# Window attention: q and k rows stored as 64 rows a head, fewer and larger transfers a group of heads

### What is the reference?

```python
def heads(W):
    return (x @ W.T).reshape(B, S, NUM_HEADS, HEAD_DIM).transpose(0, 2, 1, 3)
q, k, v = (heads(Wq), heads(Wk), heads(Wv))
attn = jnp.einsum('bhqd,bhkd->bhqk', q, k) * SCALE
band = jnp.abs(idx[:, None] - idx[None, :]) <= WINDOW      # layer 0
attn = jnp.where(band[None, None], attn, -jnp.inf)
attn = jax.nn.softmax(attn, axis=-1)
out = jnp.einsum('bhqk,bhkd->bhqd', attn, v)
...
# layer 1: the same with a causal band of 128 keys, and beside it a linear attention
```

### What does the change do?

The stacks have 64 rows a head: after each 6 product rows there are 2 constant rows, zeros in q and ones in k. They are written to HBM once, in the stage of constants at the start (four transfers). Head pairs are now neighbours, so a group's q is one load of 128 partitions, and its k another. Three of the constant q rows take the maxima, with two transfers a group, and their landing is counted on two semaphores, one for even and one for odd groups; SyncE no longer waits for it. Matmuls contract over 64 rows. GpSimd copies a group's values with one instruction instead of two. The output weights are loaded in one transfer each.

```diff
@@ make_constants
+        pad = st.sb("pad", [P, 2, SEQ], BF16)
+        s_pad, s_pads = st.sem("pad_set"), st.sem("pads_stored")
...
+                sp.wait_ge(s_pad, 2)
+                for n, stack in enumerate(stacks):
+                    rows = stack.rearrange("b h (e k) n -> (b h) e k n", k=8)
+                    for k in (6, 7):
+                        sp.dma_start(rows[:, :, k, :], spread(pad[:, n, :], 8, 1)).then_inc(s_pads, 16)
                 sp.wait_ge(s_parts, 1)
                 for k in range(3):
                     sp.dma_start(C["bias_rows"][k:k + 1, :], parts[0:1, k, :]).then_inc(s_moved, 16)
                 sp.wait_ge(s_moved, 48)
+                sp.wait_ge(s_pads, 64)
...
             def _(pool):
+                pool.memset(pad[:, 0, :], 0.0).then_inc(s_pad, 1)
+                pool.memset(pad[:, 1, :], 1.0).then_inc(s_pad, 1)
...
-ROWS = 48
+ROWS = 64
@@ project
-                            rows = stack[bass.ds(c, 1), :, :, :].rearrange("a h (e k) n -> (a h e) k n", k=6)
+                            rows = stack[bass.ds(c, 1), :, :, :].rearrange("a h (e k) n -> (a h e) k n", k=8)
@@ window_attention
-                sp.sem_inc(s_mrow, 1)
-
                 def load(b, g):
                     for stack, dst in ((q_stack, qs), (k_stack, ks)):
-                        for hh in range(2):
-                            src = stack[bass.ds(b, 1), 8 * hh + 2 * g:8 * hh + 2 * g + 2, :, :]
-                            sp.dma_start(dst[64 * hh:64 * hh + ROWS, g, :, :],
-                                         src.rearrange("a h r n -> r (a h) n")).then_inc(s_load[g], 16)
+                        src = stack[bass.ds(b, 1), 4 * g:4 * g + 4, :, :]
+                        sp.dma_start(dst[:, g, :, :], src.rearrange("a (p hh) r n -> (hh r) (a p) n", hh=2)).then_inc(s_load[g], 16)
 
                 def max_rows(q, g):
 
                     sp.wait_ge(s_nrow, q + 1)
-                    for hl in range(4):
-                        hh, prl = hl // 2, hl % 2
-                        sp.dma_start(qs[64 * hh + ROWS:64 * hh + LIVE, g, prl, :],
-                                     nrow[12 * hl:12 * hl + 12, g % 2, :]).then_inc(s_mrow, 16)
-                    sp.wait_ge(s_mrow, 1 + q * 64 + 64)
                     sp.sem_inc(s_sp, 1)
+                    for hh in range(2):
+                        sp.dma_start(qs[64 * hh + 6:64 * hh + 6 + 17:8, g, :, :],
+                                     nrow[24 * hh:24 * hh + 24, g % 2, :]).then_inc(s_mrow[g % 2], 16)
...
-                            rows = slice(64 * hh, 64 * hh + LIVE)
+                            rows = slice(64 * hh, 64 * hh + 64)
```

More of the change, by code:

```diff
@@ L73, in spread, with make_constants @@
     return ap.unsqueeze(axis).broadcast_to(shape[:axis] + [n] + shape[axis:])
-def make_constants(nc, C, row_biases, loads):
+def make_constants(nc, C, row_biases, loads, stacks):
     n_bias = sum(n for _, n in row_biases)
@@ L1191, in _ @@
                     sp.wait_ge(s_out[v], 1 + 96 * (nb // 4))
[L1197 to L1201, removed]
 def window_attention(nc, C, name, q_stack, k_stack, v_all, causal, x=None, Wo=None, oT_all=None):
@@ L1209, in window_attention @@
     H = P // 2
-    LIVE = ROWS + 3
     if causal:
@@ L1264, in window_attention @@
         ks = st.sb("k_rows", [P, 4, 2, SEQ], BF16)
[L1265 to L1268, removed]
+        nmax = st.sb("minus_max", [P, 2, 2, 8])
+        nrest = st.sb("minus_max_rest", [P, 2, 2, 8])
+        nparts = st.sb("minus_max_parts", [P, 2, 2, 3, 8], BF16)
         nrow = st.sb("max_rows", [48, 2, P], BF16)
@@ L1276, in window_attention @@
         s_load = [st.sem(f"group{g}_landed") for g in range(4)]
-        s_ones, s_one_rows = st.sem("ones_set"), st.sem("one_rows_landed")
         s_p1, s_max, s_split = st.sem("scores1_ready"), st.sem("max_ready"), st.sem("max_split")
-        s_chain, s_nt, s_nrow, s_mrow = st.sem("split_chain"), st.sem("max_turned"), st.sem("max_rows_ready"), \
-            st.sem("max_rows_landed")
+        s_chain, s_nt, s_nrow = st.sem("split_chain"), st.sem("max_turned"), st.sem("max_rows_ready")
+        s_mrow = [st.sem(f"max_rows_landed_{n}") for n in ("even", "odd")]
         s_p2, s_exp, s_pv = st.sem("scores2_ready"), st.sem("weights_ready"), st.sem("weights_used")
@@ L1344, in _ @@
                     load(0, g)
[L1345 to L1348, removed]
                 max_rows(0, 0)
@@ L1353, in _ @@
             def _(pool):
-                pool.memset(ones[:, :], 1.0).then_inc(s_ones, 1)
                 pool.memset(vs[:, :, :, :, :], 0.0).then_inc(s_vz, 1)
                 def copy_values(b, g):
[L1359 to L1362, removed]
+                    pool.tensor_copy(vs[:, g, :, :, 0:VC],
+                                     v_all[:, bass.ds(b * 4, 4), 4 * g:4 * g + 4, :]).then_inc(s_v, 1)
                 def split(q, g):
@@ L1415, in pass1 @@
                     if n == 0:
-                        pe.wait_ge(s_load[g], b * 64 + 64)
+                        pe.wait_ge(s_load[g], b * 32 + 32)
                     pe.sem_inc(s_go, 1)
@@ L1420, in pass1 @@
                         for hh in range(2):
-                            rows = slice(64 * hh, 64 * hh + ROWS)
+                            rows = slice(64 * hh, 64 * hh + 64)
                             pe.matmul(ps[64 * h:64 * h + 64, 2 * pair + hh, at:at + k1 - k0],
@@ L1432, in pass2 @@
                     if n == 0:
-                        pe.wait_ge(s_mrow, 1 + q * 64 + 64)
-                        if isinstance(q, int) and q == 0:
-                            pe.wait_ge(s_one_rows, 32)
+                        pe.wait_ge(s_mrow[g % 2], (q - g % 2) * 16 + 32)
                     pe.sem_inc(s_go, 1)
@@ L1471, in values @@
                     if call == 0:
-                        pe.wait_ge(s_v, q * 2 + 2)
+                        pe.wait_ge(s_v, q + 1)
                         pe.wait_ge(s_sT, 1 + q)
@@ L1475, in values @@
                         for hl in range(4):
-                            hh, prl = hl // 2, hl % 2
+                            prl, hh = hl // 2, hl % 2
                             mm = pe.matmul(p_oT[32 * hl:32 * hl + 32, q0:q1], vs[:, g, k, hl, :],
@@ L1584, in rows @@
                     if not isinstance(q, int) or q >= 2:
-                        act.wait_ge(s_mrow, 1 + (q - 1) * 64)
+                        act.wait_ge(s_mrow[g % 2], (q - g % 2) * 16)
                     act.activation(nrow[:, g % 2, :], turn_bf, ACT.Copy).then_inc(s_nrow, 1)
@@ L1628, in maxima @@
                     dve.tensor_reduce(
-                        nmax[:, g % 2, prl:4:2, tiles],
+                        nmax[:, g % 2, :, 4 * prl:4 * prl + 4][:, :, tiles],
                         ps[:, 2 * pair:2 * pair + 2, 0:count * w].rearrange("p a (i w) -> p a i w", w=w),
@@ L1810, in load @@
                             src = stack[bass.ds(b, 1), 8 * hh + 2 * g:8 * hh + 2 * g + 2, :, :]
-                            sp.dma_start(dst[64 * hh:64 * hh + ROWS, g, hh if dst is ks else 0, :, :],
+                            sp.dma_start(dst[64 * hh:64 * hh + 64, g, hh if dst is ks else 0, :, :],
                                          src.rearrange("a h r n -> r (a h) n")).then_inc(s_load[g], 16)
@@ L1835, in products @@
                         hh, prl = hl // 2, hl % 2
-                        rows = slice(0, 64 + ROWS)
+                        rows = slice(0, P)
                         mm = pe.matmul(ps[:, c, hl * P:(hl + 1) * P],
@@ L2156, in build @@
         acc_rows = nc.dram_tensor("acc_rows", [nt * P, D], F32, kind="Internal").ap()
+        q_stack = nc.dram_tensor("q_stack", [8, NH, 64, SEQ], BF16, kind="Internal").ap()
+        k_stack = nc.dram_tensor("k_stack", [8, NH, 64, SEQ], BF16, kind="Internal").ap()
         make_constants(nc, C, row_biases, loads=[
             (x[:, :, :], a["x"].rearrange("b (t p) d -> p (b t) d", p=P)), (wg[:, :], a["Wg"]), (wr[:, :], a["Wr"]),
-            (bg[:, :], a["bg"].broadcast_to([P, 8]))])
+            (bg[:, :], a["bg"].broadcast_to([P, 8]))], stacks=(q_stack, k_stack))
         def moe(name):
@@ L2176, in ffn @@
                             BIAS_AT["b2"], out)
-        q_stack = nc.dram_tensor("q_stack", [8, NH, ROWS, SEQ], BF16, kind="Internal").ap()
-        k_stack = nc.dram_tensor("k_stack", [8, NH, ROWS, SEQ], BF16, kind="Internal").ap()
         def attn0():
@@ L2187, in attn0 @@
                     norm_stage(nc, C, "attn", x, xT_all=xT,
-                               loads=[(d[:, :], a[n]) for d, n in zip(w, ("Wq", "Wk", "Wv"))]
-                               + grouped_rows(w[3], a["WoT"]))
+                               loads=[(d[:, :], a[n]) for d, n in zip(w, ("Wq", "Wk", "Wv", "WoT"))])
                     project(nc, C, "attp", xT, w[0][:, :], w[1][:, :], w[2][:, :], q_stack, k_stack, v_all)
@@ L2202, in attn1 @@
                     (wa[:, :], a["AWqkv_a"]), (ws[:, :], a["AWqkv_s"]),
```

(3 more changed lines are left out.)

### What did one profiled run look like?

The page is one execution under the profiler, slowest core; times in us unless marked ns, Lnnn a source line. Parts: engine busy times, 40 slices in busy tenths (PEclk is TensorE's granted clock), DMA queues, the critical chain, the costliest instruction groups (busy, mean ns, idle before and its releaser), DMA issues. The chain is left out here.

```text
span 2000.5 us, 49112 instructions
## 1 busy us (share of the span) xinstructions
PE 1380.4 (69%) x16464; PEld 825.5 (41%) x16464; DVE 1011.9 (51%) x2593; ACT 810.4 (41%) x1401; POOL 657.2 (33%) x1087
## 2 busy tenths in 40 slices
PE   3865699997893049775166888784999783059773
PEld 1333355554331026444134566453565451036442
DVE  5465577775546861000655666395782326851000
ACT  1535377775451042211153667571452421142220
POOL 3441111110260147777012121101440100337875
PEclk9987699998896559888586999997999896559887
DMA  1007111110002013333272222052330011013333
GB/s 43 11 6 248 55 52 49 51 54 11 11 0 85 0 35 64 61 62 32 55 252 65 61 57 65 19 189 94 114 109 0 11 30 54 0 43 63 61 62 67
DMA packets 133646, 120.05 MB, mean 60 GB/s; under 512 B 19795, under 2 KB 120792, under 8 KB 133514
## 3 DMA queue, kind: packets, MB, share of 16 engines
q1 hardware_dynamic: 111018, 102.00, 16.5%
q0 software_dynamic: 22528, 16.79, 6.3%
HBM read 63.31 MB, written 56.62 MB: 60 GB/s over the span
## 5 line engine op out<-in xcount | busy, mean ns | idle before, releaser
L1628 DVE TENSOR_REDUCE attw_minus_max<-attw_banks 128x2 f32<-128x640 f32 (+1 forms) x192 | 177.9, 955 | 70.6 <-PE attw_banks L1407 66.3
L1605 ACT ACTIVATE attw_weights<-attw_banks 128x768 f32<-128x768 f32 (+1 forms) x192 | 165.5, 881 | 64.1 <-PE attw_banks L1407 63.8
L1628 DVE TENSOR_REDUCE two_minus_max<-two_banks 128x4 f32<-128x768 f32 x128 | 119.4, 953 | 94.3 <-PE two_banks L1407 94.2
L1605 ACT ACTIVATE two_weights<-two_banks 128x768 f32<-128x768 f32 (+1 forms) x128 | 115.2, 917 | 60.3 <-PE two_banks L1407 60.1
L857 POOL DMA_INDIRECT acc_rows<-ffn1m_y,ffn1m_ids_added x64 | 100.3, 1568 | 22.1 <-issue 19.4
L857 POOL DMA_INDIRECT acc_rows<-ffn0m_y,ffn0m_ids_added x64 | 100.0, 1563 | 22.1 <-issue 19.4
L1407 PE MATMUL attw_banks<-all_mask_le_ge,all_ident_bf 64*64 64x128 bf16 (+2 forms) x2048 | 98.2, 223 | 2.2 <-issue 2.0
L1422 PE MATMUL attw_banks<-attw_k_rows,attw_q_rows 48*64 48x320 bf16 (+1 forms) x1024 | 71.3, 311 | 37.8 <-DMA attw_k_rows<-k_stack 27.7
L952 ACT ACTIVATE ffn0m_hidden<-ffn0m_banks,ffn0m_b 128x512 f32<-128x512 f32 x64 | 41.5, 689 | 131.6 <-POOL ffn0m_b L847 105.2
L952 ACT ACTIVATE ffn1m_hidden<-ffn1m_banks,ffn1m_b 128x512 f32<-128x512 f32 x64 | 41.5, 689 | 131.5 <-POOL ffn1m_b L847 105.4
L914 PE MATMUL ffn0m_banks<-ffn0m_xgT,ffn0m_w 128*128 128x512 f32 x128 | 72.2, 716 | 31.4 <-ACT ffn0m_hidden L952 29.7
(11 more groups left out here) (531 smaller groups left out, 3354.3 us busy)
## 6 DMA issues: line engine op xcount, KB each, us to landing
two_q_rows<-q_stack SPq DMA_DIRECT2D x128, 96.0 KB, 2.2
two_k_rows<-k_stack SPq DMA_DIRECT2D x128, 96.0 KB, 2.3
attw_q_rows<-q_stack SPq DMA_DIRECT2D x64, 96.0 KB, 2.2
attw_k_rows<-k_stack SPq DMA_DIRECT2D x64, 96.0 KB, 2.2
q_stack<-two_parts SPq DMA_DIRECT2D x16, 384.0 KB, 2.8
k_stack<-two_parts SPq DMA_DIRECT2D x16, 384.0 KB, 3.0
acc_rows<-all_x SPq DMA_DIRECT2D x2, 2048.0 KB, 8.7
ffn0m_w<-in_F SPq DMA_DIRECT2D x16, 256.0 KB, 2.7
```

The source lines that it names most:

```text
L1605: act.activation(pt[:, (g * U + n) % NB, :, 0:w], ps[:, 2 * pair:2 * pair + 2, 0:w], ACT.Exp, scale=SCALE).then_inc(s_exp, 1)
L1628: dve.tensor_reduce(nmax[:, g % 2, prl:4:2, tiles], ps[:, 2 * pair:2 * pair + 2, 0:count * w].rearrange("p a (i w) -> p a i w", w=w), AXX, ...
```

### What were the times without the change?

| what | value |
|---|---|
| device time, median of 3 | 2005.23 us (2004.35 to 2014.0) |
| the profiled execution's own time | 2002.21 us |
| its span in the trace | 2000.5 us |
| busy share: PE, DVE, ACT, POOL | 69%, 51%, 41%, 33% |
| mean granted TensorE clock | 0.837 of full speed |
| second passes of `attw` | 219.2 to 481.9 us |
| second passes of `two4` | 1066.1 to 1281.2 us |
| PE busy in 219 to 482 us, in 1066 to 1282 us | 243.32 us, 183.23 us |

### What was expected?

TensorE was taken to set the pace of both window attentions. Gains of 14 us (causal), 3 us (two-sided) and 1.5 us at each start sum to 20; less 7 for constants, 13 us less: 1992 us, range 1982 to 2005.

### Faster or slower?

New time over old: 0.9939, so faster.

The changed kernel takes 1994.88 us (median, 1988.51 to 2003.12) where the kernel before takes 2007.16 us (2002.32 to 2016.6) beside it: ratio 0.9939, 95% interval 0.992 to 0.9958, or 12.3 us less (8.4 to 16.1 us). The profiled execution of the changed kernel took 1992.95 us, its span is 1991.3 us (2000.5 us before).

What follows compares the result with a forecast made beforehand.

Steps and rivals of the forecast that it cites:

- The causal stage: Second passes of the causal attention: 14 of TensorE's 16.1 us of waiting for transfers of maxima gained, other waits taking over a little.
- SyncE's earlier loads: SyncE's queue in the attentions: loads go out sooner, as it no longer waits for the maxima to land; no separate price.
- The two-sided stage: Two-sided window attention: 3 us gained, where TensorE has 2.2 of 50 us free and shows no wait for maxima.
- The longer contraction at no price: Matmuls over more contraction rows: column counts stay the same, so no time is added.
- The first group of each attention: Start of each of the two window attentions: 1.5 us gained, since the first second pass waits for the same chain.
- The constants: Stage of constants at the start: storing 4 MB of constant rows takes 17 us and lengthens the stage by 5 to 9, say 7.
- The way to slower that did not come: Stores of three projections 8 us slower each from new strides, constants costing 9 us: 2018 us; chance of slower 0.11.

### Why was the prediction right, and which of its steps were not?

**The main cause.** In the causal attention SyncE issued four small transfers of maxima a group, 2.99 us in all, between the copy of the maxima and the next group's second pass, and TensorE stood waiting for them, 16.1 us in 22 of 32 groups. With two transfers (1.55 us to issue) the wait is gone, and the stage's second passes take 198.4 us instead of 215.0. Cutting four transfers to two in the kernel before, with no other change than the order of the maxima in their tiles to suit, took 19.2 us off the whole (1987.13 us against 2006.33 us) and brought the stage to 196.3 us; going back to four in the full change brought it to 212.5 us. That is shown from both sides. How long TensorE was without work, by its records, between the first and the last second pass says it best:

| kernel | transfers a group | causal: length, without work (us) | two-sided: length, without work (us) |
|---|---|---|---|
| before | 4 | 215.0, 32.4 | 262.7, 19.5 |
| changed | 2 | 198.4, 19.1 | 260.0, 19.4 |
| before, with two transfers alone | 2 | 196.3, 16.1 | 258.8, 19.0 |
| changed, with four transfers | 4 | 212.5, 32.1 | 260.9, 21.1 |
| changed, with the wait for the landing put back | 2 | 198.1, 18.9 | 262.0, 20.3 |
| changed, with the constants stored one stage later | 2 | 199.3, 18.5 | 261.6, 20.5 |

**The causal stage: right, and its size too.** The prediction took 14 of the 16.1 us of waiting as gained, since other waits would take over. TensorE's time without work fell by 13.3 us (32.4 to 19.1): in front of the second pass its waits fell from 19.7 to 4.3 us, and others grew by some 2 us. The stage gained 16.6 us because TensorE's busy time fell as well, from 182.6 to 179.3 us. That part was not predicted, and its cause is open: it was 180.4 us with four transfers in the changed kernel, so most of it does not come from their number.

**SyncE's earlier loads: no gain in this stage.** The prediction said the loads would go out sooner, without giving it a price of its own. They do (in one group at 1158.13 us, just ahead of the second pass at 1158.66 us, where before they went out at its start), but with SyncE's wait for the landing put back the causal stage took 198.1 us, the same. The two-sided stage took 262.0 us with that wait and 260.0 us without, but 261.6 us in another kernel without it, the one with the constants moved, so one trace each settles nothing there.

**The two-sided stage: 3 us predicted, 2.7 us measured, by luck.** The prediction took the gain out of the time that TensorE has free there. That time did not shrink: it was 19.5 us before and 19.4 us after, and the waits name no transfer of maxima in either kernel. The 2.7 us are TensorE's busy time, 243.2 us before and 240.6 us after, for the same number of matmuls. It lies between 239.8 and 241.7 us in the other five kernels, the changed one with four transfers (239.9 us) among them, and no run shows why the kernel before has more; the length of the stage differs by 1.6 us between two kernels with the same attention code (260.0 and 261.6 us).

**The longer contraction at no price: right.** The median matmul of the second pass took 293 ns in the two-sided and 243 ns in the causal attention, with 51 rows as with 64.

**The first group of each attention: wrong.** The prediction counted 1.5 us twice, since the first second pass waits for the same chain. From the first matmul of the first pass to that of the second, the causal stage took 10.9 us before and 10.8 us after. Its first wait, on TensorE before and after:

```profile
1066.18 0.53 PE L1441 MATMUL two_banks<-two_q_rows,two_k_rows 51*64 51x192 bf16 x8 [1.91 <-DMA two_q_rows<-two_max_rows]
```

```profile
1067.52 0.54 PE L1429 MATMUL two_banks<-two_q_rows,two_k_rows 64*64 64x192 bf16 x8 [1.90 <-DVE two_minus_max L1616]
```

The wait of 1.9 us is as long and only has another name. VectorE's maxima, which free the PSUM banks, ended at 1066.02 us before and at 1067.37 us after, some 0.15 us ahead of the second pass in both, so a sooner landing could win nothing. In the two-sided stage the same distance is 13.1 us before and after, and its first wait named VectorE already before (1.79 us in both).

**The constants: right in kind, over-sized.** The prediction priced 4 MB of stores at the start with 17 us, and 5 to 9 us of it, say 7, outside the stage that hides them. The first norm statistic came 5.2 us later. From the first issue of the stores at 10.61 us to that statistic at 26.75 us there are 16.1 us, so the stores took less than the 17 us of the estimate, which came from a 2 MB store of another shape. With the stores moved one stage on, the next attention started 4.7 us sooner, so the stores, with the small transfers that queue behind them, are the cause; that kernel as a whole measured no faster (1999.84 us).

**The way to slower that did not come.** The larger strides of the stacks might have slowed the stores of the three projections by 8 us each. From the statistics of the norm to the first second pass, projection included, the two-sided attention took 85.3 us before and 85.1 us after, the causal one 85.8 and 85.2 us, the latter at the same clock of 0.70. In the other three kernels with the new strides it took 84.3 to 84.9 us ahead of the two-sided attention, but 88.5 to 91.5 us ahead of the causal one, at clocks of 0.67 to 0.69. The stores are of the same kind in both, so the strides themselves cost nothing that can be seen; what goes with the longer times is the clock. The third projection, ahead of the linear attention, is the one that took longer (below).

**What the sum held by chance.** Of the gains that the prediction added up, the traces show the 13.3 us of idle time in the causal stage, and of the costs the 5.2 us at the start: some 8 us less. The stages that the change touches gave -16.6, -2.7 and +5.2 us, together 14.1 us less; the whole is 12.3 us faster (8.4 to 16.1). In the two profiled executions 5.9 us were lost again in the projection ahead of the linear attention, whose instructions the change leaves as they were; the 5.9 us by which TensorE's busy time fell in the two attention stages happen to make up for them. That stretch goes with TensorE's granted clock: six traces give 114.9 us at 0.83, 115.7 at 0.82, 116.2 at 0.79, 120.8 at 0.76, 123.6 at 0.75 and 130.7 at 0.69. The 123.6 us are of the kernel before with two transfers alone, whose stacks and projections are those of the kernel before, so the 64-row stacks aren't needed for such a loss. Two variants of the full change, with the landing wait put back and with the constants moved, were on the whole slower than their stages promise (2001.37 and 1999.84 us). The mean clock of every execution is on record, and theirs was lower: 0.831 and 0.829 on average, against 0.8325 for the full change and 0.835 for the kernel before. Among the 26 executions of the kernel before those at 0.832 took 2009.3 to 2013.3 us and those at 0.841 took 1997.6 and 1999.7 us, so a clock lower by a few thousandths goes with a loss of this size. (By an estimate from these numbers, 16.6 us less at a clock near 0.97 lower the mean over some 2000 us by only 0.001.) Why it was lower, and whether the change makes that more frequent, stays open. The other parts of the change (one copy on GpSimd, the output weights in one transfer, longer contractions in the linear attention) were not run alone; all that lies outside the start, the second passes of the two attentions and that projection differs by 1.0 us together.

### What carries over to other kernels?

Where a small transfer stands in a chain between two engines, count its issues: here each cost SyncE some 0.75 us for 3 KB, and halving their number took the wait off the path, while the wait for their landing on the issuing engine cost the causal stage nothing. A wait that the trace puts down to a transfer may hide a second one that ends at the same time (here 1.91 us for a DMA became 1.90 us for VectorE), so such a wait was worth nothing at the start of the stage, while the 22 named waits of the whole stage, 16.1 us, were worth 13.3 to 16.3 us of idle time. And a stage that comes out as long as forecast may do so for another reason: split it into busy and idle time before the forecast is believed. Data that is constant over the whole program is worth storing in a stage with an idle DMA queue: at the start it cost 5.2 us, of which 4.7 us came back one stage later, though the whole kernel measured no gain from it.

### What did the runs show of the hardware?

The granted clock fell to half, 1.2 GHz, in the midst of dense work. The busy times and the clock of the changed kernel in four stretches of the projection ahead of the linear attention:

```profile
1284.00:1294.00 10.00, 10.00 (x48) 6.04 (x47) 8.66 (x16) 8.11 (x16) 0.62 (x1) 1.00 0.02 7
1294.00:1304.00 10.00, 10.00 (x39) 5.50 (x38) 9.24 (x16) 8.27 (x16) 1.24 (x2) 0.87 0.75 262
1304.00:1314.00 10.00, 10.00 (x32) 4.81 (x30) 8.96 (x16) 6.80 (x13) 1.06 (x1) 0.67 0.58 203
1314.00:1324.00 10.00, 10.00 (x27) 5.70 (x27) 5.43 (x11) 4.54 (x10) 0.62 (x1) 0.50 0.45 157
```

TensorE's records cover all of each 10 us, and yet the clock goes from 1.00 (2.4 GHz) to 0.50, and with it the matmuls from 48 to 27 in 10 us; before, the same projection ran at 1.00 in the four stretches from 1300 to 1340 us. The Trainium skill, in "TensorE: Matmul & The Clock Gate", section "What's actually happening", says that "the default state is throttled, and activity releases the throttle". By that rule alone the busy stretch should have kept its clock; the trace shows a fall in it, and the measurement decides.

Issuing a transfer was not free, nor did it go with its size: a transfer of 3 KB of maxima took SyncE some 0.75 us, a load of 256 KB 0.40 us. The Trainium skill, in "DMA: Bandwidth & Descriptors", section "Anatomy of one DMA — SWDGE (gpsimd) path", gives the dispatch on the sequencer about 50 ns, for GpSimd's way of issuing. That way isn't SyncE's, and no run here shows what the 0.75 us consist of; the runs show that four such issues took 2.99 us of SyncE's queue and two took 1.55 us, and give no time of its own for the landing behind them.
